# Attention max and score tiles as two 64-row products side by side, with exponentials of 1024 columns

### Which function is being tuned?

```python
def attn(x):                       # T = 1024, H = 16, D = 8
    q, k, v = split(x @ W_qkv + b_qkv)
    bias = slopes[:, None, None] * minimum(idx[None, :] - idx[:, None], 0)
    w = softmax(einsum('bhtd,bhsd->bhts', q, k) / sqrt(D) + bias)
    return einsum('bhts,bhsd->bhtd', w, v).reshape(B, T, C) @ W_proj + b_proj

def ffn(x):                        # 16 experts of 64, top 2, and a shared one
    p, e = top_k(sigmoid(x @ gate_w + gate_b), 2)
    p = p / sum(p)
    return x + mlp(x, shared) + sum_k(p_k * mlp(x, expert[e_k]))

x = x + 0.5 * ffn(layernorm(x))
x = x + attn(layernorm(x))
x = x + 0.5 * ffn(layernorm(x))
```

### What was edited?

A block of `q_heads` now has 64 rows (two heads) with one head's rows multiplied by a mask of ones and zeros, so that the products for max tiles and scores contract over 64 partitions instead of 128. Two of them, on rows 0 to 63 and on rows 64 to 127, are issued one after the other into two PSUM banks. ScalarE writes these blocks straight from PSUM with the mask as its scale; GpSimd's copies, the zeroing of `q_heads` and `q_turned` go. One exponential reads two neighbouring banks, 1024 columns. Tiles and scores rotate over the same three pairs of banks (fixed banks in the first steps), and a table built at the start says how many pairs of max tiles stand ahead of each score step, and which waits each needs. The positions of turns, of `pv` and of the second half's norm, keys and values in the programs are moved to match; `acc_ps` moves from bank 4 to bank 7.

```diff
+        "mask": np.arange(P)[:, None] // JW % 2 == np.arange(2),
...
-PAIR = 2
-UNITS = GH * TPS // PAIR
-LEAD = 18
-TURN_AT = {0: 6, 1: 5, 2: 2, 3: 2}
-TURN_LATER = 3
-THIRD = 2 * UNITS
-SIXTH = 6 * UNITS
+HALVES = 2
+SLOTS_OF_HALF = GH // HALVES
+ROWS = P // HALVES
+STEPS = TPS
+TILE_PAIRS = SLABS_TILES // HALVES
+FIRST_PAIRS = 5
+PAIRS_AT_FIRST = (7, 7, 8, 11, 11, 12, 14, 16, 16, 18, 19, 21, 22, 23, 24, 25, 26, 28, 28, 29, 30, 32, 32, 32, 32, 32, 32, 32, 32, 32, 32, 32)
+MORE_LEAD = 40
+TILES_FIRST = (3, 5, 6, 7, 10, 14, 15, 22, 24, 25, 26, 27)
+TURN_AT = {0: 3, 1: 2, 2: 2, 3: 2, 4: 1, 5: 1, 6: 0}
+TURN_LATER = 1
+EARLY_STEPS = 3
+RAW_STEPS = 6
 ACT_SUMS = 5
 SLOTS = 4
 DECAYS = 2
 LAST = NS * NG
+WS = LAST * STEPS
+PAIRS = LAST * TILE_PAIRS
+def pairs_before(w):
+    return PAIRS_AT_FIRST[w] if w < len(PAIRS_AT_FIRST) else min(w + MORE_LEAD, PAIRS)
...
+def place_pairs():
+    score_at, tile_banks, score_after, tile_after = {}, {}, {}, {}
+    user = {b: (0, 0) for b in range(8)}
+    def take(banks, frees):
+        needs = [user[b] for b in banks]
+        for b in banks:
+            user[b] = frees
+        return max(t for t, _ in needs), max(e for _, e in needs)
+    def take_tiles(n, banks):
+        tile_banks[n] = banks
+        tile_after[n] = [take(banks[k:k + 1], (HALVES * n + k + 1, 0)) for k in range(HALVES)]
+    def take_scores(w, bank):
+        score_at[w] = bank
+        score_after[w] = take((bank, bank + 1), (0, w + 1))
+    def single(n, banks):
+        return tuple(banks[(HALVES * n + k) % len(banks)] for k in range(HALVES))
+    done, turn = 0, 0
+    def place_scores(w):
+        nonlocal turn
+        if 0 <= w < RAW_STEPS:
+            take_scores(w, (2, 0, 2, 2, 2, 2)[w])
+        elif w >= 0:
+            take_scores(w, turn % 3 * 2)
+            turn += 1
+    for w in range(-1, WS):
+        if w not in TILES_FIRST:
+            place_scores(w)
+        ahead = FIRST_PAIRS if w < 0 else max(done, pairs_before(w))
+        for n in range(done, ahead):
+            if 0 <= w < EARLY_STEPS:
+                take_tiles(n, single(n - FIRST_PAIRS, (4, 7, 6)))
+            elif w < RAW_STEPS:
+                take_tiles(n, single(n, (0, 1, 4)))
+            else:
+                take_tiles(n, (turn % 3 * 2, turn % 3 * 2 + 1))
+                turn += 1
+        done = ahead
+        if w in TILES_FIRST:
+            place_scores(w)
+    return score_at, score_after, tile_banks, tile_after
+SCORE_AT, SCORE_AFTER, TILE_BANKS, TILE_AFTER = place_pairs()
...
-            return bank[(0, 1, 7)[b % 3]]
-        def score_of(u):
-            if u >= SIXTH:
-                return bank[(1, 7, 0, 3, 5, 2)[(u - SIXTH) % 6]]
-            return bank[(2, 3)[u % 2]] if u < THIRD else bank[(5, 2, 3)[(u - THIRD) % 3]]
-        def score_before(u):
-            if u >= SIXTH:
-                return u - 6
-            return u - 2 if u < THIRD else u - 3
+        def tile_of(t):
+            return bank[TILE_BANKS[t // HALVES][t % HALVES]]
+        def score_of(w, half):
+            return bank[SCORE_AT[w] + half]
...
-                def heads_of(g, done, before):
-                    for j in range(GH):
-                        rows = rows_of_head(j)
-                        pool.wait_ge(done, before + j)
-                        pool.tensor_copy(q_heads[rows, g, j], q_turned[rows, g]).then_inc(done, 1)
-                def plain_heads():
-                    pool.wait_ge(q_copied_s, 1)
-                    heads_of(1, q_heads_s, 0)
-                    pool.wait_ge(q_heads_s, GH)
-                def heads_less_top(G):
-                    pool.wait_ge(top_copied_s, G + 1)
-                    heads_of(G % NG, top_rows_s, G * GH)
-                    pool.wait_ge(top_rows_s, (G + 1) * GH)
...
+                def masked(rows, g, slot, source, done):
+                    act.activation(q_heads[rows, g, slot], source, ACT.Identity,
+                                   scale=mask[rows, slot:slot + 1]).then_inc(done, 1)
...
                 def maxima(G):
                     act.wait_ge(top_turned_s, G + 1)
-                    if G == 1:
-                        act.wait_ge(q_heads_s, GH)
-                    elif G >= NG:
-                        act.wait_ge(top_rows_s, (G - NG + 1) * GH)
-                    act.activation(q_turned[:, G % NG], mx_of(G), ACT.Copy).then_inc(top_copied_s, 1)
-                def exp(u):
-                    w, pair = divmod(u, PAIR)
+                    for slot in range(SLOTS_OF_HALF):
+                        masked(slice(0, P), G % NG, slot, mx_of(G), top_rows_s)
+                def exp(w):
                     if w >= SLOTS:
                         act.wait_ge(pv_s, w - SLOTS + 1)
-                    act.wait_ge(score_s, u + 1)
-                    act.activation(probs[:, w % SLOTS, 2 * pair:2 * pair + 2],
-                                   score_of(u).rearrange("p (j t) -> p j t", j=2), ACT.Exp).then_inc(exp_s, 1)
+                    act.wait_ge(score_s, w + 1)
+                    at = SCORE_AT[w] * BANK
+                    act.activation(probs[:, w % SLOTS], ps[:, at:at + HALVES * BANK].rearrange("p (j t) -> p j t", j=GH),
+                                   ACT.Exp).then_inc(exp_s, 1)
...
-                def tile(b):
-                    G, r = divmod(b, SLABS_TILES)
-                    p, g = divmod(G, NG)
-                    j, i = divmod(r, NI)
-                    if r == 0:
-                        pe.wait_ge(rows_done_s[p], g + 1)
-                    if b == 0:
-                        pe.wait_ge(ffn1.silu_s, NS * N)
-                    if b < 2 * NI:
-                        pe.wait_ge(first_act_s, j + 1)
-                    elif G == 0:
-                        pe.wait_ge(first_dve_s, j - 1)
-                    elif G == 1:
-                        pe.wait_ge(q_heads_s, j + 1)
-                    elif p == 0:
-                        pe.wait_ge(later_heads_s, (g - 2) * GH + j + 1)
-                    if b >= 3:
-                        pe.wait_ge(tile_free_s, b - 2)
-                    at = key_column(1, 0, i) if p == 1 else OWN if i == 0 else 0
-                    pe.matmul(tile_of(b), q_heads[:, g, j, i * P:(i + 1) * P],
-                              k_rows[:, g, at:at + SLAB], start=True, stop=True).then_inc(tile_s, 1)
+                def first_in_aux(n):
+                    return TILE_BANKS[n][1] == 5 and all(TILE_BANKS[k][1] != 5 for k in range(n))
+                def tiles(n):
+                    for half in range(HALVES):
+                        t = HALVES * n + half
+                        G, _, slot, i = tile_at(t)
+                        p, g = divmod(G, NG)
+                        if t % SLABS_TILES == 0:
+                            pe.wait_ge(rows_done_s[p], g + 1)
+                        if t == 0:
+                            pe.wait_ge(ffn1.silu_s, NS * N)
+                        if tile_of(t) is bank[6] and n < 8:
+                            pe.wait_ge(ffn1.x_s, NS)
+                        if G == 0:
+                            pe.wait_ge(first_act_s, slot + 1)
+                            pe.wait_ge(first_dve_s, 1)
+                        elif p == 0:
+                            pe.wait_ge(plain_s, (g - 1) * SLOTS_OF_HALF + slot + 1)
+                        freed, read = TILE_AFTER[n][half]
+                        if freed > 0:
+                            pe.wait_ge(tile_free_s, freed)
+                        if read > 0:
+                            pe.wait_ge(exp_s, read)
+                    if first_in_aux(n):
+                        pe.wait_ge(v_done_s, NS)
+                    for half in range(HALVES):
+                        t, rows = HALVES * n + half, rows_of_half(half)
+                        at = key_column(1, 0, i) if p == 1 else OWN if i == 0 else 0
+                        pe.matmul(tile_of(t), q_heads[rows, g, slot, i * P:(i + 1) * P],
+                                  k_rows[rows, g, at:at + SLAB], start=True, stop=True).then_inc(tile_s, 1)
                 def turn_maxima(G):
-                    if G == 1:
-                        pe.wait_ge(ffn1.x_s, NS)
-                    if G > 0:
-                        pe.wait_ge(top_copied_s, G)
+                    if G > 1:
+                        pe.wait_ge(top_rows_s, G * SLOTS_OF_HALF)
                     if G > 2:
                         pe.wait_ge(y_read_s, G - 2)
                     pe.wait_ge(top_parts_s, G + 1)
@@ -1335,35 +1381,28 @@
                         ins = pe.transpose(mx_of(G)[:, i * P:(i + 1) * P], q_blocks[:, i, G % NG], ident)
                     ins.then_inc(top_turned_s, 1)
-                def scores(u):
-                    w, pair = divmod(u, PAIR)
+                def scores(w):
                     G, s = divmod(w, TPS)
                     p, g = divmod(G, NG)
-                    heads = slice(2 * pair, 2 * pair + 2)
-                    if u == 0:
-                        pe.wait_ge(first_dve_s, 2)
```

(135 more changed lines are left out.)

103 lines of the change are left out of this document (46 added, 57 removed).

### What did one profiled run look like?

The page is one execution under the profiler, slowest core; times in us unless marked ns, Lnnn a source line. Parts: engine busy times, 40 slices in busy tenths (PEclk is TensorE's granted clock), DMA queues, the critical chain, the costliest instruction groups (busy, mean ns, idle before and its releaser), DMA issues.

```text
span 154.3 us, 2735 instructions; the slowest of 8 cores (151.8 to 154.3 us)
## 1 busy us (share of the span) xinstructions
PE 142.1 (92%) x850; PEld 92.3 (60%) x850; DVE 105.9 (69%) x299; ACT 89.3 (58%) x189; POOL 87.9 (57%) x144
## 2 busy tenths in 40 slices
PE   6968998999999999999898999999999998888981
PEld 2326764775775676854555756665555544667870
DVE  3238959699649567699994799989785314349861
ACT  3016397624843954495695557586866997124740
POOL 8152679859898367852865559874606320001760
PEclk9999999999999999999999999999999999999999
DMA  4899970000000026171020303000000000000001
GB/s 63 202 268 327 333 205 6 0 0 0 2 0 0 0 56 155 38 166 52 18 62 13 99 0 88 18 0 2 0 4 0 2 0 4 0 0 0 4 0 34
DMA packets 5661, 8.57 MB, mean 56 GB/s; under 512 B 816, under 2 KB 3312, under 8 KB 5520
## 3 DMA queue, kind: packets, MB, share of 16 engines
q1 hardware_dynamic: 5504, 8.33, 20.2%
q10 hardware_dynamic: 144, 0.08, 0.3%
HBM read 5.92 MB, written 0.13 MB: 39 GB/s over the span
## 4 chain that ended last, share of the span: by engine, by line
PE 60%; DVE 5%; ACT 4%; POOL 3%; issue 2%; POOLq 1%; DVEq 0%; ACTq 0%
PE psum L1385 10%; PE psum L1323 10%; PE psum L1139 9%; PE psum L1365 8%; PE psum L1201 6%; PE psum L1220 3%; PE psum L1361 2%; PE psum L1183 2%; PE psum L1397 2%; DVE hidden L947 1%; PE psum L1277 1%; PE psum L1335 1%; POOL rstd L507 1%; PE psum L1252 1%; POOL q_heads L535 1%
## 5 line engine op out<-in xcount | busy, mean ns | idle before, releaser
L766 ACT ACTIVATE probs<-psum 128x512 f32<-128x512 f32 x64 | 35.5, 602 | 14.6 <-PE psum L1365 8.2
L441 POOL TENSOR_TENSOR hidden_low<-hidden,hidden_high 128x512 fp32r<-128x512 f32 (+3 forms) x25 | 28.8, 1155 | 16.0 <-ACT hidden_high L712 15.8
L1323 PE MATMUL psum<-k_rows,q_heads 128*128 128x512 f32 x64 | 25.2, 415 | 0.1
L1000 DVE CUSTOM_DVE_ANT_0 silu<-psum,decay 128x512 f32<-128x512 f32 x32 | 20.3, 687 | 3.5 <-PE psum L1323 3.5
L535 POOL CAST q_heads<-q_turned 32x256 fp32r<-32x256 f32 x36 | 14.2, 395 | 14.8 <-ACT q_turned L759 12.4
L993 DVE TENSOR_REDUCE top<-psum 128x1 f32<-128x512 f32 x32 | 20.3, 682 | 3.0 <-PE psum L1323 2.8
L712 ACT ACTIVATE hidden_high<-hidden 128x512 fp32r<-128x512 f32 (+3 forms) x27 | 15.0, 558 | 11.8 <-DVE hidden L947 11.8
L1139 PE MATMUL psum<-xT_high,w_gate_up_high 128*128 128x512 f32 (+1 forms) x51 | 19.7, 386 | 0.6 <-DVE w_gate_up_low L421 0.4
L947 DVE TENSOR_TENSOR hidden<-gated,psum 128x512 f32<-128x512 f32 (+1 forms) x24 | 14.3, 597 | 8.3 <-PE psum L1183 6.5
L1365 PE MATMUL psum<-q_heads,k_rows 128*128 128x512 f32 x48 | 19.2, 439 | 0.0
L1139 PE MATMUL psum<-xT_low,w_gate_up_high 128*128 128x512 f32 (+1 forms) x51 | 18.2, 358 | 0.0
(11 more groups left out here) (136 smaller groups left out, 257.5 us busy)
## 6 DMA issues: line engine op xcount, KB each, us to landing
decay_exp<-in_decay_exp_dram SPq DMA_DIRECT2D x1, 1024.0 KB, 13.3
decay<-in_decay_dram SPq DMA_DIRECT2D x4, 256.0 KB, 7.4
raw_rows<-keys_high SPq DMA_DIRECT2D x8, 128.0 KB, 2.7
x<-in_x_dram SPq DMA_DIRECT2D x2, 256.0 KB, 7.3
probs<-in_down_dram SPq DMA_DIRECT2D x1, 512.0 KB, 7.4
probs<-in_gate_up_dram SPq DMA_DIRECT2D x1, 512.0 KB, 8.2
q_all<-in_q_all_dram SPq DMA_DIRECT2D x1, 512.0 KB, 9.3
raw_rows<-keys_low SPq DMA_DIRECT2D x4, 128.0 KB, 2.7
```

The source lines that it names most:

```text
L441: eng.tensor_tensor(hid_parts[1][n % RING][rows, 0:F.width], hid[n % HID][rows, 0:F.width], hid_parts[0][n % RING][rows, 0:F.width].bitcas ...
L766: act.activation(probs[:, w % SLOTS, 2 * pair:2 * pair + 2], score_of(u).rearrange("p (j t) -> p j t", j=2), ACT.Exp).then_inc(exp_s, 1)
L1000: dve.tensor_tensor_reduce(junk[:, b % 2], tile_of(b), table, 1.0, -3.0e38, ALU.add, ALU.max, top[:, b:b + 1]).then_inc(tile_free_s, 1)
L1323: pe.matmul(tile_of(b), q_heads[:, g, j, i * P:(i + 1) * P], k_rows[:, g, at:at + SLAB], start=True, stop=True).then_inc(tile_s, 1)
```

### What were the times without the change?

| | |
|---|---|
| time, median of 2 runs | 157.19 us (157.01 to 157.38) |
| the profiled execution's own time | 156.36 us |
| its span, slowest core (6) | 154.3 us |
| spans of the 8 cores | 151.8 to 154.3 us |
| granted TensorE clock, all cores | 0.992 to 1.000 |
| TensorE (PE) busy | 142.1 us, 92% |
| VectorE (DVE) busy | 105.9 us, 69% |
| ScalarE (ACT) busy | 89.3 us, 58% |
| GpSimd (POOL) busy | 87.9 us, 57% |
| share of PE in the chain that ended last | 60% of the span |

### Faster or slower?

Slower: a run takes 2.6% more time than it did.

The changed kernel takes 162.39 us (median of 11 runs, 159.99 to 163.31) against 156.92 us before (10 runs). The ratio is 1.0256 with a 95% interval of 1.0216 to 1.0295: slower by 2.6%. It is less than the ratio of the two medians (1.035) because it compares fast executions alone, and the profiled one is not among them, though in the fast ones the clock is down on as many cores (0.95 to 0.99). The profiled execution took 162.39 us itself; its slowest core has a span of 160.6 us.

What follows compares the result with a forecast made beforehand. TensorE was taken to bound the attention, busy 57.8 of 60.0 us; with 14.7 us gone, VectorE's 47 us, some 3 us filling and emptying and about 7 us waits leave 55 to 56: 157.2 - 5 = 152.2 us, range 148.8 to 156.8.

Steps and rivals of the forecast that it cites:

- 14.7 us of TensorE work leave: Attention's max tiles and score products: 128 products paired side by side, two in the time of one, save 64 x 0.23 us.
- Not all of it is gained, VectorE is the next limit: Attention: VectorE must still read 64 max tiles at about 0.69 us, so its 47 us become the next limit.
- Some 10 us for filling, emptying and waits on pairs of banks, 5 us of gain left: Attention: some 3 us for filling and emptying, about 7 us for shared bank pairs; 55 to 56 of 60 us remain.
- ScalarE hardly changes: Attention: 32 exponentials of 1024 columns save perhaps 2 us; eight more copies of about 0.4 us give it back.
- The first scores start about 1 us earlier: Start of the scores: GpSimd loses four head copies of 395 ns behind each set of maxima, about 1 us gained.
- The strongest way to the other side: Attention: in-order TensorE queue idles VectorE and ScalarE by turns, or half-height products do not overlap; 158 us, slower chance 0.11.

### Why was the prediction wrong?

The forecast was 152.2 us, 3% faster; the kernel became 162.39 us, 2.6% slower by the ratio. The main cause of its being slower than before is TensorE's clock, and beside it a new order that costs more at full clock than the side-by-side products bring. Against the forecast the order weighs more: the attention was to take 59 to 60 us of 63.9, it takes 65.6 at full clock, some 6 us more than forecast, and the clock adds 2.7 to 4.3.

**The clock, a term that the forecast did not have.** The kernel before is granted 2.4 GHz on every core all through the attention. The changed one is granted 1.2 GHz for 7 to 14 us, first from between 75 and 80 us on, on seven of eight cores of the profiled execution. Their attention takes 68.3 to 69.9 us; on the core whose clock held it takes 65.6 us. So of the 4.3 to 6.0 us by which their attention is longer than before, the clock is 2.7 to 4.3. That it is the clock was tested: with idle products put where TensorE waits, real work as it was, the clock held on all eight cores, their attention took 67.1 us, and the kernel was 1.0% slower than before and not 2.6. What brings the fall about is shown only in part. The 64-row form can do it without waits: alone in the kernel before it let the clock fall on all eight cores, on three of them with TensorE counted as busy for all of the 2 us ahead of the fall, and the time was 164.59 us. The new order's waits can do it without the 64-row form: with the change's products over 128 rows the clock fell for a short time on one core of eight, behind a stretch of 4.2 us with TensorE idle for 1.7. In the change both are there, and either cure works, filling the waits or making the early products 128 rows high (seven of eight cores; TensorE's idle time ahead of the fall also went from 1.6 to 0.8 us of 6). How much each has in the change's fall stays open. The Trainium skill, in "TensorE: Matmul & The Clock Gate", Part 1, describes two levels of TensorE's clock that follow how busy it has been; the levels agree, 0.50 and 1.00 of 2.4 GHz here, and the busy time that a profile counts does not tell which is granted. Nor do the runs part what the 64-row form brings at once: fewer rows at work, and pauses at changes of shape that count as busy.

**"14.7 us of TensorE work leave": mis-sized.** With the changed kernel's tiles and scores over 128 rows, its order as it was (it adds masked rows, so its values are others, but the amount of work is the same), TensorE was busy for 63.3 us of the attention, and over 64 rows, at full clock, for 54.3: 9.0 us left, not 14.7 (against the kernel before, 61.7, it is 7.4). Products do run side by side, and a pair directly behind another pair costs 0.23 us. But the forecast took 0.23 us for every pair, and the first product after one of another shape costs 0.43 us: a 64-row tile alternating with a 128-row product took 0.43 us for each of the two, where each had taken 0.23. Pairs stand between turns over 128 rows and products with the values in 32 columns, so the shape changes again and again. The kernel before showed the price: a tile right behind the products with the values took 0.43 us in its chain of waits.

**"Not all of it is gained, VectorE is the next limit": right in kind.** VectorE's tile reads stayed at 0.69 us each and its busy time in the attention at 48.4 us, as forecast. The Trainium skill says in "TensorEngine Tiling (Array Packing)", section "PSUM Bottleneck", that tiling speeds up TensorE but not the emptying of PSUM; the trace agrees, 48.3 us of VectorE before and 48.4 after. Of the 9.0 us of TensorE time, 4.2 us reached the end of the attention: with the same change over 128 rows it took 69.8 us, over 64 rows 65.6.

**"Some 10 us for filling, emptying and waits on pairs of banks, 5 us of gain left": the size of the waits was wrong, and the sign of the outcome with it.** The forecast had the attention end 4 to 5 us sooner (its own terms, 46 to 48 us and 10 of waits, add up to 56 to 58 of 60 us, a gain of 2 to 4), and had no measured row for the 10 us. With VectorE's busy time unchanged, its idle time had to shrink by as much; it grew, from 15.7 us of the attention to 17.2 at full clock. TensorE's own idle time grew from 2.2 to 11.3 us, among it 3.8 us in front of tiles for VectorE's reads, 3.0 in front of turns for GpSimd's split and 1.7 for exponentials to free a bank. The new order over 128 rows at full clock made it 5.9 us longer, 69.8 against 63.9 us, so that even with the side-by-side products it is 1.7 us longer. No one part holds it. Exponentials of 512 columns, each waiting for its own bank, gave back 1.1 us; the old table of tiles and GpSimd's old order, on top, 1.8 us; 3.0 us are left with the common pairs of banks, the masked copies, the coarser steps and the moved places of turns and products with the values, not told apart. The old table alone, on the changed kernel with its clock held up, made it worse (68.2 against 67.1 us), and GpSimd's old order alone gave 0.3 to 1.0 us of the attention at most and no measurable time (1.028 against 1.026).

**"ScalarE hardly changes": right in its sum.** It is busy for 47.8 us of the attention after 47.1. The 32 exponentials of 1024 columns take 31.8 us against 35.5 (3.7 us saved, not 2), and the masked copies take it back.

**"The first scores start about 1 us earlier": wrong.** They start 7.9 us after the last sum's copy in both kernels: the maxima are turned half a microsecond later, behind max-tile pairs that arrive every 1.35 us where single tiles came every 0.61 us, and ScalarE writes two masked copies where it wrote one. GpSimd's four copies did go. The first four exponentials, one group, end 2.5 us later than the same eight did before (17.4 against 14.9 us into the attention, at full clock).

**The strongest way to the other side** was named as products that do not overlap, or VectorE and ScalarE idling by turns, at 158 us. The second came true and more: VectorE's idle time did not shrink at all, and with the clock's fall filled away the kernel took 159.61 us. The first did not. The clock was not among the ways.

### What carries over to other kernels?

When a change takes work away from TensorE or halves the height of its products, ask first what clock it will be granted, and look at every core's clock, not at the slowest core's page; here filling the waits, or taller products early on, where VectorE sets the pace anyway, gave back 2.2 to 2.6 of the 5.4 us that the attention had lost on the median core. Count a product at its price behind a product of another shape, 0.43 us here against 0.23, before summing what a smaller form saves; the trace before the change already has such rows. A coarser unit that two consumers share, such as a pair of banks, costs waits that no busy time shows: compare at equal clock and equal work, one part at a time, and set windows by the start of the stage, since cores come to it up to 3 us apart.

### What did the runs show of the hardware?

- The granted clock fell to 0.50 with TensorE busy for 2.00 of the 2 us ahead of it (64-row products in the old order). With 128-row products in the new order TensorE was idle for 1.7 us of the same 4.2 us on every core, no single wait over 0.7 us, and the clock fell there on one core and held on seven.
- Cores with the same program part at the fall: core 0 and core 5 of the change did the same up to 77 us, and ended the attention 4.2 us apart (69.82 and 65.59 us). On cores whose clock held, the attention agrees within 0.06 us.
- A change of product shape costs about 0.20 us on TensorE (0.43 against 0.23 us), and the profile counts it as busy.
- One exponential over two banks takes 1031 ns, two over one bank 1204 (2 x 602).
